# First ffn product starts on two other banks, and its quantized input tiles are transposed by DMAs

### What does this kernel compute?

```python
# x: (16, 2048, 1024) f32; weights shared by both ffn blocks
def bitlinear(x, W, b):
    w_scale = clip(mean(|W|), EPS)
    Wq = clip(round(W / w_scale), -1, 1) * w_scale              # ternary weights
    x_scale = clip(max(|x|, axis=-1), EPS)                      # per token
    xq = clip(round(x * (127 / x_scale)), -128, 127) * (x_scale / 127)
    return xq @ Wq.T + b

def ffn(x, W1, b1, W2, b2):                                     # 1024 -> 4096 -> 1024
    return bitlinear(gelu(bitlinear(x, W1, b1)), W2, b2)

x = x + attn_a(layernorm(x))      # gated causal convolutions between two projections
x = x + ffn(layernorm(x))
x = x + attn_b(layernorm(x))      # causal attention, one head of 1024
x = x + ffn(layernorm(x))
```

### Which lines change?

`mm1` and the gelu that reads it go round banks 0, 1, 4, 5 (group 16, the first of the second ffn, keeps the old order), and the wait for the evicted tile moves from the start of `mm1` to its third step, the first that writes bank 4. The transposes of quantized tiles leave TensorE, and their copies leave ScalarE: SyncE issues a transposing DMA per tile from `xbf` to `xqT` once the tile is quantized, between the loads of the next tiles. `mm1`, and the writer that reuses `xbf`, wait for the DMA's semaphore. Layer-normed tiles of the other two stages are still transposed by TensorE.

```diff
-def h_bank(b):
-    return (4, 5, 0, 1)[b % 4]
+def h_bank(G, b):
+    return (4, 5, 0, 1)[b % 4] if G == 16 else (0, 1, 4, 5)[b % 4]
...
+        def transpose_x(X):
+            G, t = (n_xq(X) - 1) // 2, X % 2
+            sync.wait_ge(s_xq, n_xq(X))
+            if G >= 2:
+                sync.wait_ge(s_m1, 16 * (G - 1))
+            sync.dma_start(out=xqT[:, (G % 2) * 2048:(G % 2 + 1) * 2048].rearrange(
+                "p (c n) -> p c n", c=DC)[:, :, t * 128:(t + 1) * 128], in_=xbf[:, t * D:(t + 1) * D],
+                transpose=True).then_inc(s_dt[dt_of(X)[0]], 16)
...
                 if k < NG - 1:
                     load_x(base + 2 * k + 2 + 3)
+                    transpose_x(base + 2 * k + 2)
                     load_x(base + 2 * k + 3 + 3)
+                    transpose_x(base + 2 * k + 3)
...
             own(vector.tensor_scalar(xs, xs, col[:, 2:3], MAGIC, OP.mult, OP.add))
-            if X >= 2:
-                vector.wait_ge(s_tx, X - 1)
+            if X % 32 < 2:
+                vector.wait_ge(s_tx, n_t(X - 2))
+            else:
+                vector.wait_ge(s_dt[dt_of(X - 2)[0]], dt_of(X - 2)[1])
...
         def mm1(f, k):
             G = 16 * f + k
             base = 32 if f == 0 else 96
-            tensor.wait_ge(s_te, base + 2 * k + 2)
+            for X in (base + 2 * k, base + 2 * k + 1):
+                tensor.wait_ge(s_dt[dt_of(X)[0]], dt_of(X)[1])
...
-            elif k >= 2:
-                tensor.wait_ge(s_res, base + 2 * (k - 2) + 2)
+            if G == 17:
+                tensor.wait_ge(s_gel, 16 * 17)
             for b in range(16):
+                if k >= 2 and b == 2:
+                    tensor.wait_ge(s_res, base + 2 * (k - 2) + 2)
...
-                    o0 = h_bank(b) * 512 + c * 256
+                    o0 = h_bank(G, b) * 512 + c * 256
```

More of the change, by code:

```diff
@@ L52, in n_xq, with n_t, dt_of @@
     return X - 32 + 1 if X < 64 else X - 64 + 1
+def n_t(X):
+    return X + 1 if X < 32 else X - 32 + 1
+def dt_of(X):
+    n = n_xq(X) - 1
+    return n % 4, 16 * (n // 4 + 1)
 def n_rb(O):
@@ L93, in misc_order @@
     yield ("W", 1)
-    yield ("T", 32)
-    yield ("T", 33)
     for f in range(2):
@@ L111, in misc_order @@
                 yield ("R", 16 * f + k)
[L112 to L116, removed]
+            if k >= NG - 1 and f == 0:
                 for X in range(64 + 4 * (k - 15), 68 + 4 * (k - 15)):
@@ L131, in misc_order @@
                 yield ("T", 64 + r + 8)
-            if r in (29, 30):
-                yield ("T", 96 + r - 29)
             if 28 <= r < TT - 1:
@@ L312, in build_nc @@
     s_te = sem("s_te")
+    s_dt = [sem("s_dt%d" % n) for n in range(4)]
     s_rl = [sem("s_rl0"), sem("s_rl1")]
@@ L363, in misc_free @@
         kind, n = MISC[m]
-        return {"T": (s_te, n + 1), "W": (s_ws, n + 1), "G": (s_ge, n + 1), "U": (s_ue, 1), "K": (s_ke, n + 1),
+        return {"T": (s_te, n_t(n)), "W": (s_ws, n + 1), "G": (s_ge, n + 1), "U": (s_ue, 1), "K": (s_ke, n + 1),
                 "C": (s_ce, 1), "M": (s_mr, n + 1), "R": (s_rbe, n + 1), "Q": (s_qe, n + 1),
@@ L466, in attn_a @@
                     load_x(34 + (2, 7, 10).index(i))
+                if s == 1 and i in (10, 13):
+                    transpose_x(32 + (i == 13))
                 if s == 1 and i in (0, 2, 6, 10):
@@ L513, in attn_b @@
                     load_x(96 + r - 26 + 3)
+                if r in (29, 30):
+                    transpose_x(96 + r - 29)
                 if r == 30:
@@ L1083, in norm @@
                 out = xbf[:, lo:lo + D]
-                if X >= 2:
-                    scalar.wait_ge(s_tx, X - 1)
+                if X in (64, 65):
+                    scalar.wait_ge(s_dt[dt_of(X - 2)[0]], dt_of(X - 2)[1])
+                elif X >= 2:
+                    scalar.wait_ge(s_tx, n_t(X - 2))
                 if X >= 66:
@@ L1092, in t_evict @@
             q, t = X // 32, X % 32
-            scalar.wait_ge(s_tx, X + 1)
+            scalar.wait_ge(s_tx, n_t(X))
             src_ap = mb(("T", X)).rearrange("p (c n) -> p c n", c=DC)
@@ L1099, in t_evict @@
                 out = xTa[:].rearrange("p (c n) -> p c n", c=DC)[:, :, i * 128:(i + 1) * 128]
-            elif q == 2:
+            else:
                 b = t // 4 % 6
@@ L1107, in t_evict @@
                     "p (c n) -> p c n", c=DC)[:, :, (t % 4) * 128:(t % 4 + 1) * 128]
[L1108 to L1113, removed]
             scalar.copy(out, src_ap).then_inc(s_te, 1)
@@ L1163, in _ @@
                     norm(32 + (i == 9))
-                elif i in (10, 13):
-                    t_evict(32 + (i == 13))
         def gelu(f, k, b):
             G = 16 * f + k
-            bank = psm[:, h_bank(b) * 512:(h_bank(b) + 1) * 512]
+            bank = psm[:, h_bank(G, b) * 512:(h_bank(G, b) + 1) * 512]
             scalar.wait_ge(s_m1, 16 * G + b + 1)
@@ L1199, in ffn @@
                         scalar.copy(wbk[:, n * 512:(n + 1) * 512], mf(("K", n))).then_inc(s_ke, 1)
[L1200 to L1203, removed]
+                if f == 0 and k == NG - 1:
                     t_evict(64)
@@ L1209, in ffn @@
                     t_evict(67)
-                elif f == 0:
+                elif f == 0 and k == NG:
                     for X in (68, 70):
@@ L1248, in attn_b @@
                     norm(96 + r - 27)
-                if r in (29, 30):
-                    t_evict(96 + r - 29)
             for b in range(16):
@@ L1275, in trans @@
             b = misc(("T", X))
[L1276 to L1279, removed]
+            tensor.wait_ge(s_xn, X + 1)
             for c in range(DC):
@@ L1340, in attn_a @@
                     trans(16 + i)
-                elif i in (10, 13):
-                    trans(32 + (i == 13))
         def mm1(f, k):
@@ L1450, in ffn @@
                     spread(G)
-                more = ([base + 2 * k + 2, base + 2 * k + 3] if k < NG - 1 else
-                        list(range(64 + 4 * (k - 15), 68 + 4 * (k - 15))) if f == 0 else [])
+                more = list(range(64 + 4 * (k - 15), 68 + 4 * (k - 15))) if f == 0 and k >= NG - 1 else []
                 if k == 0:
-                    trans(more[0])
-                    trans(more[1])
                     continue
@@ L1473, in proj_q @@
             m = misc(("Q", n))
-            tensor.wait_ge(s_te, 64 + 4 * b + 4)
+            tensor.wait_ge(s_te, n_t(64 + 4 * b + 3))
             for dc in range(DC):
@@ L1482, in proj_v @@
                 m = misc(("V", 2 * t + eh))
-                tensor.wait_ge(s_te, 64 + t + 1)
+                tensor.wait_ge(s_te, n_t(64 + t))
                 for dc in range(DC):
@@ L1522, in attn_b @@
                     trans(64 + r + 8)
-                if r in (29, 30):
-                    trans(96 + r - 29)
                 if 28 <= r < TT - 1:
```

### What does the profiler show before the change?

The page is one execution under the profiler, slowest core; times in us unless marked ns, Lnnn a source line. Parts: engine busy times, 40 slices in busy tenths (PEclk is TensorE's granted clock), DMA queues, the critical chain, the costliest instruction groups (busy, mean ns, idle before and its releaser), DMA issues.

```text
span 3392.9 us, 49799 instructions; the slowest of 8 cores (3371.7 to 3392.9 us)
## 1 busy us (share of the span) xinstructions
PE 2916.5 (86%) x18176; PEld 1757.0 (52%) x18278; DVE 2131.8 (63%) x2377; ACT 1246.8 (37%) x1765; POOL 465.7 (14%) x698
## 2 busy tenths in 40 slices
PE   4875589447569999999998999998889999999999
PEld 2332234114446666766664444444557576666665
DVE  4665368446667677676766454544477767676774
ACT  4984289202213342423333322221224242333321
POOL 2002410142110101101011110100011010101010
PEclk9987799778779999999999999999999999999999
DMA  6754754575541111112123322322231111111111
GB/s 177 149 133 165 235 164 109 132 245 172 153 148 44 63 51 58 51 43 69 44 68 120 112 100 69 103 91 75 75 112 50 51 57 44 69 45 63 45 49 39
DMA packets 83599, 325.90 MB, mean 96 GB/s; under 512 B 8672, under 2 KB 8928, under 8 KB 76896
## 3 DMA queue, kind: packets, MB, share of 16 engines
q1 hardware_dynamic: 66304, 258.74, 22.4%
q0 software_dynamic: 17056, 63.97, 8.5%
HBM read 266.05 MB, written 79.69 MB: 102 GB/s over the span
## 4 chain that ended last, share of the span: by engine, by line
PE 67%; DVE 8%; ACT 8%; DMA 7%; issue 6%; POOL 3%; SPq 0%; DVEq 0%; ACTq 0%; POOLq 0%
PE psm L1364 25%; PE psm L1399 25%; PE psm L1545 4%; PE psm L1502 3%; PE mcf L1485 3%; PE mcf L1476 3%; ACT p0b L1137 2%; DMA xring<-x_in 2%; ACT p2b L1137 2%; ACT p1b L1137 2%; DMA t_s<-thr_t 1%; PE psm L1318 1%; POOL rring L557 1%; DVE oring L862 1%; DMA thr_w<-w_t 1%
## 5 line engine op out<-in xcount | busy, mean ns | idle before, releaser
L1364 PE MATMUL psm<-xqT,t1b 128*128 128x256 bf16 x8192 | 906.8, 274 | 62.9 <-DVE oring L862 48.0
L1399 PE MATMUL psm<-t2b,hq 128*128 128x512 fp8e4 x4096 | 917.7, 382 | 5.1 <-DMA t2b<-t_s 5.1
L1364 PEld LDWEIGHTS psm<-xqT,t1b 128*128 128x128 fp8e4 x8192 | 802.5, 98 | 173.2 <-issue 77.3
L1177 ACT ACTIVATE hb<-psm,ppt,ws 128x256 f32<-128x256 f32 x1024 | 521.4, 561 | 579.4 <-PE psm L1364 566.0
L908 DVE TENSOR_REDUCE hmx<-hb 128x256 f32<-128x2048 f32 (+2 forms) x160 | 465.4, 2909 | 304.9 <-ACT hb L1177 301.2
L1399 PEld LDWEIGHTS psm<-t2b,hq 128*128 128x128 bf16 x4096 | 400.5, 98 | 461.7 <-issue 17.5
L557 POOL TENSOR_TENSOR rring<-rring,brow 128x1024 f32<-128x1024 f32 x96 | 225.4, 2349 | 1401.7 <-DMA rring<-xc 738.7
L1318 PE MATMUL psm<-xTa,winb 128*128 128x512 bf16 x1503 | 345.0, 388 | 57.1 <-ACT p0b L1137 48.4
L1114 ACT COPY xqT<-mcb 128x1024 bf16<-128x1024 bf16 x64 | 64.6, 1012 | 643.7 <-PE mcb L1282 643.7
L889 DVE TENSOR_TENSOR hb<-hb,diag 128x4096 f32<-128x4096 f32 x64 | 283.0, 4422 | 3.7 <-DVE diag L883 0.5
L1318 PEld LDWEIGHTS psm<-xTa,winb 128*128 128x128 bf16 x1536 | 150.9, 99 | 249.5 <-issue 81.6
(11 more groups left out here) (125 smaller groups left out, 2693.7 us busy)
## 6 DMA issues: line engine op xcount, KB each, us to landing
absb<-w_t SPq DMA_DIRECT2D x32, 1024.0 KB, 7.6
thr_w<-w_t POOLq DMA_DIRECT2D x32, 1024.0 KB, 7.7
rring<-x_in SPq DMA_DIRECT2D x32, 512.0 KB, 6.4
xa<-oring SPq DMA_DIRECT2D x32, 512.0 KB, 4.5
xring<-xa SPq DMA_DIRECT2D x32, 512.0 KB, 3.3
rring<-xa SPq DMA_DIRECT2D x32, 512.0 KB, 4.1
xb<-oring SPq DMA_DIRECT2D x32, 512.0 KB, 2.9
xring<-xb SPq DMA_DIRECT2D x32, 512.0 KB, 3.6
```

Of the source, the lines that this page charges most:

```text
L1177: a = scalar.activation(hb[:, hc * 256:(hc + 1) * 256], bank[:, c * 256:(c + 1) * 256], AF.Gelu, bias=b1_pp[:, hc:hc + 1], scale=ws[:, 0:1])
L1364: mm = tensor.matmul(psm[:, o0:o0 + 256], t1b[:, dc * H + hc * 128:dc * H + (hc + 1) * 128], xqT[:, x0:x0 + 256], start=(dc == 0), stop=(d ...
L1399: mm = tensor.matmul(psm[:, o0 + eh * 512:o0 + (eh + 1) * 512], hq[:, (T % 4) * H + hc * 128:(T % 4) * H + (hc + 1) * 128], t2b[:, hc * D ...
```

### How long did it take before?

| | before |
|---|---|
| time, median of 3 runs | 3388.86 us |
| profiled execution, its own time | 3394.48 us |
| its span, slowest core | 3392.9 us |
| PE busy | 2916.5 us (86%) |
| DVE busy | 2131.8 us (63%) |
| ACT busy | 1246.8 us (37%) |
| L1364 (`mm1`) PE busy; share of the chain that ended last | 906.8 us; 25% |
| L1399 (`mm2`) PE busy; share of the chain that ended last | 917.7 us; 25% |
| mean granted TensorE clock, all cores | 0.950 to 0.951 |

### What did the forecast say?

The prediction took TensorE to set the pace in the ffn rounds: 3389 us less 48 (eviction wait), 25 (transposes) and 2 (stage borders) gives about 3314 us, between 3300 and 3340.

### What happened to the run time?

Change in run time: -2.3%.

The changed kernel took 3309.33 and 3310.5 us against 3387.31 to 3389.7 us of the kernel before: the ratio of the times is 0.9768, with a 95% interval of 0.9739 to 0.9796, so it is 2.0% to 2.6% faster.

The account below looks back on a forecast made before the run.

Parts of the forecast that it names:

- What bounds the kernel: In the ffn rounds: TensorE sets the pace, running without a gap except for one wait per round.
- The wait at the head of the first product: Ffn rounds: TensorE's 1.71 us wait for VectorE's eviction, 28 times, 48 us in all, was expected back whole.
- the wait wouldn't come back at the third step: First product: its third step comes 3.5 us later, when the eviction of 1.28 us is over.
- The transposes in TensorE's stream: Second product, 14 rounds of each ffn: two insertions per round, 56 times 0.44, about 25 us, all on the path.
- ScalarE's copies: Copies of the transposed tiles on ScalarE: off the path, so removing them brings nothing.
- The landing of the DMAs: Ffn rounds: no row prices the added DMA's landing; some 20 us are free for the second tile's transpose.
- a transpose of 30 us: Strongest way to slower: TensorE waits 10 us in each of 30 rounds, about 3610 us; slower had chance 0.12.
- SyncE's other issues: SyncE's queue: they stand in the same order in time as before, so should not be held up; no size given.
- The borders of the stages: The few transposes at the stage borders, outside the full ffn rounds, may give 1 to 3 us.

### Why was the prediction right?

**What bounds the kernel.** The prediction held that in the ffn rounds TensorE sets the pace, so that whatever is taken off its stream comes off the time. The main cause of the gain is just that, in two parts that add up. A round fell from 59.00 to 56.23 us, and 28 such rounds make 28 times 2.77, or 78 us, of the 79 us by which the time fell (3388.9 to about 3310 us). With the new order of banks alone a round took 57.13 us and the kernel 0.984 of its time; with the transposing DMAs alone a round took 58.11 us and the kernel 3367.89 against 3396 to 3402 us. After both, TensorE was busy for 200.00 of 200 us amid the first ffn.

**The wait at the head of the first product.** The forecast was that the wait for the last eviction goes whole, 28 times 1.71, or 48 us. With the new order of banks alone a round lost 1.87 us, which makes 52 us. The small rest is overlap: without a wait, the first matmul starts 0.17 us before the modelled end of the one ahead of it, which a wait read from the trace doesn't contain. That the wait wouldn't come back at the third step, 3.5 us on, was right: none is left there.

**The transposes in TensorE's stream.** The forecast was that two insertions of 0.44 us leave each of 28 rounds, 25 us. With the DMAs alone a round lost 0.89 us, which is two of 0.445; 28 rounds make 25 us. The start-to-start distance priced them right; the duration that the trace gives for the eight matmuls, 0.61 us, would have made it 34 us. ScalarE's copies fell out too (64 of 1.01 us each; ScalarE's busy time fell from 1246.8 to 1181.0 us), and as said that moved nothing in the rounds, where the two parts are explained by TensorE alone.

**The landing of the DMAs.** No row priced it; the argument was only that some 20 us were free in a round, and that a transpose of 30 us would make the kernel slower. The transposes land 3.1 us after their issue (median), and in the full rounds no wait for them is seen. For one that core 2 issued at 1698.39, the view of the DMAs from 1698 to 1702 us, in steps of 0.1 us, parts the moving from the rest:

```profile
GB/s 0 0 0 0 0 0 0 0 0 0 0 0 0 0 0 26 151 212 225 202 233 205 197 225 192 207 182 208 129 28 0 0 0 0 0 0 0 0 0 0
```

The first bytes move 1.1 us after the issue, and the moving takes some 1.4 us, mostly at 180 to 233 GB/s. The Trainium skill, "DMA: Bandwidth & Descriptors", section "Latency and other measured facts", gives transposing DMAs an effective 261 GB/s with a non-contiguous middle dimension, measured on one kernel, and about 350 to 400 in the contiguous case; by the lower figure 256 KB would take an estimated 1.0 us. The 1.4 us of the trace are longer.

**A step that failed.** The prediction said that SyncE's other issues keep their order and aren't held up; it didn't ask what they do to the transposes behind them. In the full rounds they do nothing that TensorE waits for. Ahead of the second group of the second ffn it failed: there two transposes stood behind 4 MB of weights on the same queue, the first one's issue took 11.1 us, and TensorE waited 17.1 us. With the weights moved behind the two transposes the wait was 4.7 us. It cost less than its length, since gelu then held the product at its fifth step and its matmuls ran longer at the lower clock: moving the weights brought the second ffn's third group forward by 4 to 11 us, depending on the core. The time of the kernel, 3306 to 3308 us, doesn't show that clear of the noise. The Trainium skill, "DMA: Bandwidth & Descriptors", section "Two DMAs through the same engine are not ordered", says that the descriptors of one queue on one DMA engine start in order but are pipelined; the trace agrees with the start in order: 5.5 MB of the transfers issued ahead moved before the first packets of the transposes. What the page says of the pipelining no run here tests.

**The borders of the stages.** The forecast was 1 to 3 us. On core 2 they gave and took more: 9.5 us less up to the second group of the first ffn, 8.9 us less from the last group of the first ffn to the second ffn, 13.8 us more in the second ffn's first group, which ends in the wait just told, and in the group behind it 6.7 us less beyond the gain of a round. Ahead of the first ffn some waits turned into others: TensorE no longer waited 16.6 us for two quantized tiles that it had to transpose, but its waits for evictions of the convolution stage grew, from 3.3 to 15.2 us in that stage's last product and from 6.3 to 12.8 us at the head of the first product, which began only 2.9 us earlier. What the other steps at the borders did was not isolated. The time as a whole fell by 79 us, of which the rounds account for 78. So the borders nearly cancel out, and that what they left is close to the 1 to 3 us forecast is luck.

### What carries over to other kernels?

Where one engine sets the pace without gaps, count what sits in its stream per round and price it from start to start; a wait at a loop's head can go away if the loop begins on buffers that are free by then, and the wait moves to the first use of the others, as the 1.71 us did here. A small transfer that has ample time in the steady rounds still has to be looked for at the borders of stages, where a bulk load may stand ahead of it on the same queue. And the length of a wait is not its price: look for what would have stopped the engine next.

### What did the runs show that I had not expected?

A transposing DMA of 128x1024 bf16 within SBUF occupied SyncE for 1.23 us, where a plain load of a tile took 0.32 to 0.34, and landed in 3.1 us (medians in the rounds). The packets of the kernel rose from 83599 to 151179, all of the rise in packets under 512 B (8672 to 76256), which is 1056 for each of the 64 transposes, while SyncE's hardware queue moved 16.8 MB more (258.74 to 275.53 MB). Its share of the 16 DMA engines' time rose only from 22.4% to 25.8%.

```profile
DMA packets 151179, 342.61 MB, mean 104 GB/s; under 512 B 76256, under 2 KB 76512, under 8 KB 144480
...
q1 hardware_dynamic: 133888, 275.53, 25.8%
```
